# Eight-core two-layer macaron block: second-layer norms turned a unit later, attention statistics a step earlier, the first gated tile transposed ahead of the output products, and more unread products at the start

**Profiler page.** One profiled execution on the slowest core, in us unless ns is written; L12 is line 12 of the kernel. 1 busy time (PEld: TensorE's weight loads), 2 busy tenths in 40 slices (PEclk: granted clock), 3 DMA queues, 4 the chain that ended last, 5 costly groups with the idle time before them and its releaser, 6 DMA issues.

```text
span 391.7 us, 7831 instructions; the slowest of 8 cores (389.0 to 391.7 us)
## 1 busy us (share of the span) xinstructions
PE 367.4 (94%) x2612; PEld 316.7 (81%) x2612; DVE 218.3 (56%) x775; ACT 270.3 (69%) x667; POOL 109.0 (28%) x217
## 2 busy tenths in 40 slices
PE   7899999999999888999999899899799989799996
PEld 5799989976777578998999899898476657799995
DVE  4443142056565734343563986944978765876852
ACT  2697887577876548888887566544879776665641
POOL 2722130024434433361300400210757650100100
PEclk9999999999999999999999999999799989999999
DMA  6992013000000000342043643420000000720620
GB/s 166 310 247 79 0 52 110 2 2 2 1 3 2 1 2 14 109 122 81 22 89 95 161 82 87 116 74 3 0 3 2 2 1 8 190 80 11 186 95 13
DMA packets 16666, 25.69 MB, mean 66 GB/s; under 512 B 2193, under 2 KB 7826, under 8 KB 16626
## 3 DMA queue, kind: packets, MB, share of 16 engines
q1 hardware_dynamic: 16626, 25.19, 23.8%
HBM read 24.66 MB, written 0.52 MB: 64 GB/s over the span
## 4 chain that ended last, share of the span: by engine, by line
PE 77%; DVE 10%; ACT 5%; issue 5%; POOL 2%; DMA 1%; DVEq 0%; ACTq 0%; POOLq 0%
PE bank L1460 15%; PE bank L1340 11%; PE bank L1341 10%; PE bank L1342 10%; PE bank L1462 8%; PE bank L1690 4%; PE bank L1713 4%; PE bank L1656 3%; PE bank L1679 2%; DVE masked L1244 2%; DVE h_f L1215 2%; PE bank L1392 2%; PE bank L1681 2%; DVE xn L1029 2%; ACT probs L911 2%
## 5 line engine op out<-in xcount | busy, mean ns | idle before, releaser
L812 ACT ACTIVATE r_f<-bank 128x512 f32<-128x512 f32 (+1 forms) x140 | 81.9, 587 | 39.0 <-PE bank L1342 37.2
L1460 PE MATMUL bank<-h,w0d 128*128 128x256 f32 x288 | 74.2, 380 | 0.4 <-ACT acc_sb L762 0.4
L911 ACT ACTIVATE probs<-masked,negmax 128x128 f32<-128x128 f32 (+1 forms) x128 | 53.5, 421 | 19.4 <-DVE negmax L1244 18.9
L735 POOL TENSOR_SCALAR probs<-probs,rsums 128x128 f32<-128x128 f32 (+1 forms) x128 | 50.7, 410 | 44.2 <-DVE rsums L1258 43.9
L1244 DVE CUSTOM_DVE_ANT_0 masked<-bank,consts 128x128 f32<-128x128 f32 (+1 forms) x128 | 36.0, 319 | 48.4 <-PE bank L1681 47.7
L1460 PEld LDWEIGHTS bank<-h,w0d 128*128 128x128 f32 x288 | 49.4, 190 | 4.6 <-ACT h L820 0.7
L1340 PE MATMUL bank<-xehi,w0hi 128*128 128x256 f32 x128 | 46.0, 359 | 1.4 <-DVE xelo L1152 1.4
L820 ACT ACTIVATE h<-r_f 128x512 f32<-128x512 f32 x72 | 45.4, 632 | 1.8
L659 POOL TENSOR_TENSOR rstd<-var,nhalf 128x2 f32<-128x2 f32 x12 | 10.5, 872 | 125.2 <-DVE var L1024 125.1
L1340 PE MATMUL bank<-xthi,w1hi 128*128 128x256 f32 x132 | 43.9, 332 | 0.0
L1341 PE MATMUL bank<-xtlo,w1hi 128*128 128x256 f32 x132 | 37.2, 282 | 0.0
(11 more groups left out here) (161 smaller groups left out, 862.3 us busy)
## 6 DMA issues: line engine op xcount, KB each, us to landing
spread<-rows SPq DMA_DIRECT2D x40, 256.0 KB, 4.9
stage<-in_w SPq DMA_DIRECT2D x16, 384.0 KB, 3.9
w0d<-in_w0d SPq DMA_DIRECT2D x6, 384.0 KB, 8.7
stage<-in_wqkv SPq DMA_DIRECT2D x4, 384.0 KB, 10.6
w1d<-in_w SPq DMA_DIRECT2D x9, 128.0 KB, 4.1
wout<-in_wout SPq DMA_DIRECT2D x1, 512.0 KB, 8.4
sel<-in_sel SPq DMA_DIRECT2D x1, 384.0 KB, 10.0
stage<-in_wa SPq DMA_DIRECT2D x1, 384.0 KB, 4.5
```

The source lines that it names most:

```text
L735: ins = nc.gpsimd.tensor_scalar(p, p, rsums[:, u % PR, t:t + 1], 1.0, ALU.mult, ALU.mult)
L812: nc.scalar.activation(r_f[:, g % RR, 0:n], bank[g % UPB][:, 0:n], func).then_inc(act_made.by(g), 1)
L911: ins = nc.scalar.activation(dst, src, ACT.Exp, bias=negmax[:, u % PR, t:t + 1], scale=-1.0, accum_out=sums[:, u % PR, t:t + 1])
L1460: mm = nc.tensor.matmul(acc_of(it), w0d[:, ch, :], h0[:, s % RING, cols], start=start, stop=stop)
```

**Old kernel.**

| | before |
|---|---|
| time, median of 3 (lowest to highest) | 393.74 us (393.47 to 393.79) |
| the profiled execution: time, span of its slowest core | 393.52 us, 391.7 us |
| spans of the 8 cores | 389.0 to 391.7 us |
| busy of the span: TensorE, its weight load | 94%, 81% |
| busy of the span: ScalarE, VectorE, GpSimd | 69%, 56%, 28% |
| chain that ended last: TensorE, VectorE, ScalarE, issue | 77%, 10%, 5%, 5% |

**Computes.**

```python
x = x + 0.5 * L0_ffn(layernorm(x))    # top 2 of 8 experts of width 512, and a shared one: relu squared
x = x + L0_attn(layernorm(x))         # 16 heads of 64, window of 64
x = x + 0.5 * L0_ffn(layernorm(x))
x = x + 0.5 * L1_ffn(layernorm(x))    # top 8 of 64 experts of width 64, and a shared one: silu
x = x + L1_attn(layernorm(x))         # 16 heads of 8 in 4 groups, window of 64
x = x + 0.5 * L1_ffn(layernorm(x))
```

**Modification.** In F1 the transpose of the next item's `xn`, its high part, its low part, the router's product and the gates' steps come one unit later (for A1 behind it, the first of the early projections too). In the second item of an attention the statistics, rstd and `xn` of the next phase come one step earlier, at 12, 12 and 14; the transpose stays at 16. VectorE adds the last attention output to x in F1 at unit 2, and no longer at 3. For the third phase ScalarE gates its half of the first tile at the last step of the attention, ahead of its activation there, and TensorE transposes the tile at the end of the attention, ahead of the output products. For the very first tile VectorE makes the half that was GpSimd's, and the unread products at the start go from 14, 4, 6 and 8 to 22, 8, 12 and 8, with 12 more behind the first unit.

```diff
--- before.py
+++ after.py
 Y_UNITS = {"F0": (0, 0, 0), "F1": (1, 2)}
+Y_ADD = {"F0": 1, "F1": 2}
...
 A1 = Attention("A1", 4, DH1, 2, 10, 6, [
     (0, "QK", 2, 0), (3, "QK", 3, 0), (8, "QK", 0, 1), (9, "V", 0, 1), (12, "QK", 1, 1), (15, "V", 1, 1)],
-    early=(10, 12, 13, 14), add_step=2)
+    early=(11, 12, 13, 14), add_step=2)
...
-ACC_OUT, TURN_ACC, X_ADD, XN, XT_LO = LAG - 1, LAG, LAG, LAG + 2, LAG + 4
-RSTD, TURN_XN, XT_HI = {"F0": LAG + 1, "F1": LAG}, {"F0": LAG + 4, "F1": LAG + 3}, {"F0": LAG + 4, "F1": LAG + 3}
-ROUTE = {"F0": LAG + 6, "F1": LAG + 5}
+ACC_OUT, TURN_ACC, X_ADD, XN = LAG - 1, LAG, LAG, LAG + 2
+RSTD, TURN_XN, XT_HI = {"F0": LAG + 1, "F1": LAG}, {"F0": LAG + 4, "F1": LAG + 4}, {"F0": LAG + 4, "F1": LAG + 4}
+XT_LO = {"F0": LAG + 4, "F1": LAG + 5}
+ROUTE = {"F0": LAG + 6, "F1": LAG + 6}
...
-A_STATS, A_RSTD, A_XN, A_XT, A_ROUTE = 13, 13, 15, 16, 17
+A_STATS, A_RSTD, A_XN, A_XT, A_ROUTE = 12, 12, 14, 16, 17
...
-GATE_ACT = {("F0", "F0"): 12, ("F0", "F1"): 12, ("F1", "F1"): 11, ("A0", "F0"): 18, ("A1", "F1"): 17}
+GATE_ACT = {("F0", "F0"): 12, ("F0", "F1"): 12, ("F1", "F1"): 12, ("A0", "F0"): 18, ("A1", "F1"): 17}
...
-    ("F1", "F1"): {11: (1, 2, 3), 12: (4, 5, 6, 7), 13: (8, 9, 10, 11), 14: (12, 13, 14, 15)},
+    ("F1", "F1"): {12: (1, 2, 3), 13: (4, 5, 6, 7), 14: (8, 9, 10, 11), 15: (12, 13, 14, 15)},
...
             def gated_x(ph, it, q):
 
-                if q == 0:
+                if (ph, it, q) == (0, 0, 0):
+                    return
+                if q == 0 or (ph, it, q) == (0, 0, 1):
                     pool.wait_ge(gate_dve.sem, gate_dve.at(ph, it, gate_dve.per["F0"]))
 
                 if xe_turned.past(ph, it, q - 1):
...
                 for c in range(NU0):
                     if ph == 0 or it or c >= len(A_ACTS):
                         act_of(ph, it, c, ACT.Relu)
-                    if (ph, it, c) == (2, 0, 0):
-                        gated_x(ph, it, 0)
                     if c in TURN_XE and (ph, it, c) != (0, 0, 0):
                         xe_hi_of(ph, it, TURN_XE[c])
                     square_of(ph, it, c)
...
                         o_out(ph, a, out_of[0], out_of[1] // a.group)
+                    if (ph, it, u) == (1, 1, HEADS + O_LAG - 1):
+                        gated_x(ph + 1, 0, 0)
                     if it and u in A_ACTS:
                         act_of(*nxt, A_ACTS.index(u), ACT.Relu if a is A0 else ACT.Silu)
...
                 elif k == 9:
                     dve.wait_ge(gate_sqrt.sem, gate_sqrt.at(ph, it, 1))
+
+                    if xe_turned.past(ph, 0, 0):
+                        dve.wait_ge(xe_turned.sem, xe_turned.at(ph, 0, 0))
...
-                if c == Y_UNITS[PHASES[ph]][-1] + 1 and prv and not is_ffn(prv):
+                if c == Y_ADD[PHASES[ph]] and prv and not is_ffn(prv):
                     y_of(prv[0], ATTENTION[PHASES[prv[0]]], 1)
...
-                    if c == XT_LO:
+                    if c == XT_LO[PHASES[ph]]:
                         xt_lo_of(*nxt, MISC)
...
+            dve.wait_ge(gate_dve.sem, gate_dve.at(0, 0, gate_dve.per["F0"]))
+            for j in range(BT):
+                ins = nc.vector.tensor_scalar(xe[:, 0, 0, j, :], xn[:, 0, j, :], gate[:, 0, j, 0:1], None, ALU.mult)
+            ins.then_inc(xe_first, 1)
             piece_lo(2)
...
             def turn_xe(ph, it, q):
-                pe.wait_ge(xe_ready.sem, xe_ready.at(ph, it, q + 1))
+                if (ph, it, q) == (0, 0, 0):
+                    pe.wait_ge(xe_first, 1)
+                else:
+                    pe.wait_ge(xe_ready.sem, xe_ready.at(ph, it, q + 1) - 1)
                 pe.wait_ge(xe_by_act.sem, xe_by_act.at(ph, it, q + 1))
...
                     last_y(ph, it, c)
-                    if c in TURN_XE and (ph, it, c) != (0, 0, 0):
+                    if c in TURN_XE and (it, c) != (0, 0):
                         turn_xe(ph, it, TURN_XE[c])
                     if (ph, it, c) == (0, 0, 1):
 
-                        keep_warm(6)
+                        keep_warm(12)
                         turn_xe(ph, it, 0)
                         keep_warm(8)
+                    if (ph, it, c) == (0, 0, 0):
+                        keep_warm(12)
                     lagged_down(ph, it, c)
                     prepare(ph, it, c)
                 tail(ph, it)
...
                         up_of_tokens(ph + 1, 0, A_UPS[a.kind].index(u))
+                if (ph, it) == (1, 1):
+                    turn_xe(ph + 1, 0, 0)
 
             pe.wait_ge(warm_made, 1)
-            keep_warm(14)
+            keep_warm(22)
             pe.wait_ge(dma_ident, 16)
             turn_xn(0, 0, MISC)
-            keep_warm(4)
+            keep_warm(8)
             pe.wait_ge(router_split, 4)
```

More of the change, by code:

```diff
@@ L430, in build @@
         warm_made = sem("warm_made")
+        xe_first = sem("xe_first")
         router_split = sem("router_split")
```

**After the run.** The edit saved 1.0% of the run time.

The changed kernel takes 389.79 us (389.40 to 389.94, 4 runs) and the kernel before 393.76 us (393.47 to 393.95, 4 runs): a ratio of 0.9898, 95% interval 0.9881 to 0.9915. That is 4.0 us faster, inside the range of the prediction, but less than two thirds of the 6.3 us forecast.

A forecast was written before the change was run, and what follows sets the result against it. TensorE, busy 94% of the span, was taken to bound the kernel. Gains of 4.8 (second-layer units and attentions), 0.9, 0.7 and 0.6 us sum to 7.0, less about 0.7 given back: 6.3 us, so 387.4 us, range 385.2 to 390.3.

The forecast's parts named there:

- TensorE's waits are where the change pays: Whole kernel: TensorE, busy 94% of the span, bounds it, so the change gains where TensorE stands still; 6.3 us net.
- Three second-layer items at 1.17 us each, 3.5 us: Second-layer units (F1): the transpose of xn, a unit later, no longer waits for VectorE; 3 x 1.17 = 3.5 us gained.
- the later gates would end in time: F1: the gates, moved a unit later, still end before the next item reads them; no cost counted.
- The attention statistics a step earlier, 1.3 us: Ends of both attentions: earlier statistics shorten the transpose's waits for VectorE; 1.3 us gained.
- The earlier add of the attention output, 0.9 us: F1: the add of the last attention output moves ahead of a product that waited 1.1 us for it; 0.9 us gained.
- The tile of the third phase, 0.7 us: Third phase's entry: output products of 3.81 us cover the copies behind TensorE's 1.4 us wait for xelo; 0.7 us gained.
- The start, 0.6 us: Kernel start: VectorE makes GpSimd's 1.35 us tile and more unread products fill a 1.2 us wait; 0.6 us net gain.
- The slower end, 396 us: Start: 30 more unread products stay at 0.23 us each, delaying the first gated pair some 3 us; 396 us, slower 0.04.

**Why the prediction was right in its direction and too high in its size.**

**The main cause.** The kernel became 4.0 us faster because TensorE, busy 94% of the span, stood still less. The largest part is the transpose of xn a unit later in the second layer: with these units put back alone the kernel took 391.60 us and not 389.79. The other gains are read from the traces, as the lead of the changed kernel, that is how much earlier ScalarE starts the same activation (median of eight cores). The start gave 1.1 us, up to the first pair of gated experts; with the old numbers of unread products this lead fell from 1.14 to -0.09 us, though the time rose only to 390.03 us, which is not clear of noise. The earlier add of the last attention output gave 1.0 us: the lead grew from 1.95 to 2.95 us where it acts, on all cores, and TensorE's wait of 1.1 us for x is gone; it was not put back alone. Against this stand losses of 0.4 us at the end of the first attention, 0.2 us at the entry of the third phase, and 0.7 us in the second attention on the cores whose clock was the same.

**What no term had: TensorE's clock in the second attention.** At its end four of the eight cores of the kernel before, the slowest among them, ran a few microseconds at a granted clock of 0.50 (core 7 from 320.0 to 323.4 us). It cost them 1.55 us, and no core of the changed kernel did so. They gained 0.8 us there where the others lost 0.7. With the attention statistics put back alone, six of eight cores dropped again. In the five kernels run with the statistics a step earlier none of the 40 cores dropped there, and in two traces with them at the old step 10 of 16 did. So the drop goes with the order of the statistics; why is open. Summed over the stages, without the second attention's first item (where the granted clock of every core drops for a time that differs from core to core, in both kernels, and hides what the code does), the changed kernel gains 3.0 us on cores whose clock did not drop before and 4.6 us on those where it did; the measured 4.0 us lie between.

**That TensorE's waits are where the change pays: right.** Its wait for xn fell from 7.0 to 0.9 us, and the time fell. But adding up the waits that close gave 6.3 us where 4.0 were measured. The sum priced what closes and hardly what opens: the wait for the masks rose from 4.0 to 6.0 us, a wait of 1.3 us for the gated tile appeared, one of 1.2 us for a copy of ScalarE in the second attention, and two in the fourth phase of 0.6 and 0.5 us. That the time still fell into the range is in part luck: two terms of 1.3 and 0.7 us brought losses at equal clock, and the start and the clock gave what was not counted.

**Three second-layer items at 1.17 us each, 3.5 us: right in two, wrong in the first.** Two gained 1.21 and 1.19 us. The fourth phase's first item lost 0.17 us, though its transpose waited no more. There the low part of the tokens, also one unit later, came to stand behind a weight piece of 0.94 us on VectorE, and the router waited 0.6 us for it. With the two exchanged, and nothing else, the item gained 0.67 us and the kernel took 388.17 us (388.04 to 389.41). That the later gates would end in time was also wrong there: TensorE waited 0.5 us for the last of them, with either order. Why that chain ends so late was not tested; two table loads of ScalarE, 1.28 us each in the trace, lie in it.

**The attention statistics a step earlier, 1.3 us: the step that failed.** They cost 0.43 us in the first attention, and 0.7 us in the second on the cores whose clock was the same. A step earlier is an order on VectorE, and the mask of the next head, for which TensorE's scores wait, went behind 0.92 us of statistics. The scores waited 1.54 us in place of 0.49: 1.05 us more, just what the transpose no longer waited. A later head then waited 0.74 us for GpSimd in place of 0.36. With the statistics back at step 13 the kernel took 388.95 us, ratio 0.9890 to the kernel before, against 0.9898 with them at 12: no time was lost by undoing it, and it was not the 391.1 us that the forecast term asks for. On all eight cores the loss of 0.42 to 0.44 us in the first attention was gone; in the second the loss of 0.7 us was gone, and the drop of the clock was back on six cores. The prediction had said that VectorE and ScalarE set the pace there, and still counted more than half of TensorE's wait as gain. It named no instruction that the earlier statistics would push back.

**The earlier add of the attention output, 0.9 us: right, 1.0 us.** TensorE's product no longer waits for x.

**The tile of the third phase, 0.7 us: wrong in sign, -0.2 us.** The first half was foreseen, that ScalarE's part is late and TensorE waits in front of the products (1.34 us where it had waited 0.81). The second was not: xelo was to be made under the 3.8 us of output products, but VectorE's list has it behind the add of x, which waits for these products. TensorE waited for xelo 1.11 us, and 1.41 before. With the tile put back the kernel took 389.34 us, the same within its interval.

**The start, 0.6 us: right in sign, 1.14 us by the traces.** The credit was given first to VectorE's tile, and that is worth nothing alone: with the old numbers of unread products the lead at the first gated pair was -0.09 us. With those, neighbouring unread products started 0.213 us apart on all eight cores between 12 and 14 us; in the kernel before also on the four that had been faster at 5.8 us; with the new ones every core was at 0.109 us by 7.1 us and stayed there up to the first gated pair. A product of 256 columns each 0.213 us is the lower of TensorE's two levels, 1.2 GHz, and each 0.109 us the upper, 2.4 GHz. The Trainium skill's page "TensorE: Matmul & The Clock Gate", under "Wait — 56ns, not 53.3ns?", gives back-to-back starts of N / 1.2 GHz for a cold array and N / 2.4 GHz and about 2.5 ns for a warm one; both agree with the trace. How much of the 1.14 us VectorE's tile gives once the pace is high is open: in the kernel before TensorE waited 0.50 us for GpSimd's half on the one core that was at the upper level until 11.9 us, and on none of the others.

**The slower end, 396 us: did not come.** The 22 products at the front delayed the first transpose by 0.35 us at most, since some of them already ran at the faster level on most cores, and the 12 behind the first unit filled a wait for weights (1.47 us before, on core 7, and 0.81 us after).

**What to carry to other kernels.**

In kernels whose engines each run a fixed list, "one step earlier" for one engine is "behind something" or "in front of something" in its list: before pricing it, read which instruction is pushed back and who waits for that one. A wait closed on the bounding engine is worth its length only where the next wait on the same chain has slack; here two plain items returned it in full, one with a weight piece in the way returned none, and the attentions, where heads wait for one VectorE list, less than none at equal clock. Where TensorE's waits lie can also decide whether its clock drops, so compare stages core by core, with the granted clock beside them. To hide copies under other work, check that no engine of theirs has that other work's result in front of them.

**What the runs showed of the hardware that was not expected.**

The granted clock of the profile doesn't show TensorE's lower level on a core that has not yet been at the upper one. Between 11 and 13 us core 7 of the kernel before ran unread products 0.213 us apart, at 1.2 GHz, and its row (us, busy of PE, PEld, DVE, ACT and POOL, then PEclk, DMA share and GB/s) reads 1.00. Core 0 ran the same products at the same pace, but had been at 0.109 us before and fallen back at about 8 us, and its row, the second, reads 0.50:

```profile
11.00:13.00 2.00, 1.86 (x8) 1.68 (x9) 1.12 (x3) 0.90 (x4) 1.69 (x3) 1.00 0.98 304
...
11.00:13.00 2.00, 2.00 (x11) 1.65 (x11) 1.05 (x2) 1.63 (x5) 1.69 (x4) 0.50 1.00 301
```

At 5.8 us the level also differed from core to core in one execution of the kernel before: four cores had 0.109 us between products and four 0.213.

The step from mean and rstd to xn, two operations of VectorE, took 0.60 us at the start, with GpSimd idle, and 1.58 us in F1, where GpSimd ran a subtraction of two tensors at the same time:

```profile
221.06 1.58 DVE L1029 TENSOR_SCALAR xn<-x,mv,rstd 128x128 f32<-128x128 f32 x2
...
221.29 1.27 POOL L684 TENSOR_TENSOR hlo<-h_f,hhi 128x512 fp32r<-128x512 f32 x1 [1.32 <-ACT hhi L828]
```

xn ends at 222.64 us, just after GpSimd's 222.56, and it was this xn that TensorE waited for. The first of the two operations took 0.34 us, the second 1.32 us. The same holds for all three F1 transposes in both kernels: on every core the second took 1.31 to 1.36 us and ended 0.08 to 0.09 us after GpSimd's subtraction. The Trainium skill's page "SBUF — State Buffer", under "SBUF: two separate sides", says that VectorE in a two-port mode and GpSimd take a shared pair of ports for a whole instruction, and that the other one blocks. These rows agree with it; no run here kept GpSimd still in F1 to show it.
